# One graph network, one core: 52 equal blocks in place of 50 and a rest, selection of rows without the two scores, and another order at the start

## Chip, cores and metric

One core of a Trainium2 chip runs the whole program. The metric is the device time of one execution in microseconds (us), median of several runs. TensorE is PE in the views of the profile, VectorE is DVE, ScalarE is ACT, GpSimd is POOL, SyncE is SP.

## What is computed

The input is a graph of 12,500 nodes with 32 features and 412,500 directed edges, sorted by destination. Cut to what matters:

```python
# stage 0: a small network per edge, then the largest value per destination
h = relu(concat(x[src], x[dst], edge_attr) @ W1 + b1)
v = h @ W2 + b2
x = layernorm(x + maximum(segment_max(v, dst), x))
# three attention layers (2, 2 and 1 heads), each on the output of the one before
h = h_in @ W.T
a_s, a_d = (h * att_s).sum(-1), (h * att_d).sum(-1)      # two scores a node
logits = leaky_relu(a_s[src] + a_d[dst])
alpha = softmax of logits over the edges of one destination
out = segment_sum(alpha * h[src], dst) + bias
# at the end: x = layernorm(x + out of the third layer)
```

## The kernel before

Edges lie on 128 partitions, COLS = 3,223 on each, so a block is a stretch of columns j over all partitions: CB = 64 columns, NB = 50 blocks and a rest of TAIL = 23 columns. The program runs four stages one after the other over these blocks: stage 0 (the edge network), then the attention layers l = 0, 1, 2. Each block lies in one of two slots (k = 0, 1), so a slot is free for block b + 2 when block b is through with it.

**Two ways to fetch a row.** What a block needs of a source node, its row of a table, comes in two ways. Most columns are gathered by GpSimd, one indirect DMA of 128 rows a column (`gather_one`, L756): PG0 = CB - 12 = 52 columns a block in stage 0 (destination `ring`) and PG = CB - 18 = 46 in an attention layer (`ringg`). The others are selected by TensorE out of a copy of the table in SBUF. A node's number is split in three digits: partition p, and a column of the node grid as 7 groups of 14 (C2 = 7, C1 = 14). ScalarE builds one-hot matrices for two columns at a time (`turn0`, `turn`: seven Square, L1044 or L1144, and one Relu, L1049 or L1150). For one column TensorE then does 14 matmuls (7 groups, each value in two parts of the float; `tile0` L882, `fetch_block` L989), and VectorE multiplies the result by a one-hot of the third digit and sums over it (`product0` L1421 and `sum0` L1427; `columns` L1633 and L1637). A matmul has 14 x 32 = 448 columns in stage 0. In an attention layer a row of the table has two heads of HW = 18 numbers: a one, 16 features, and the score a_s; 17 of the 18 are selected, so a matmul has 14 x 2 x 17 = 476 columns. Two columns of a block make a pair: 9 pairs, 252 matmuls a block.

**Stage 0** (`block0` on TensorE and ScalarE). A block has 16 groups of 4 columns and runs in steps i = 0 to 17. Step i transposes group i (L903), multiplies group i - 1 by W1 (L914) and group i - 2 by W2 (L925). In steps 2 to 13 TensorE also does one of the 12 tiles of the next block. ScalarE copies the transposed group (L1063), does the Relu (L1071), empties the result (L1079), and in every second step from i = 0 makes a one-hot of the next block (`turn0`). TensorE waits at a block's start for its gathers, for `s_fill` and for all 12 selected columns (`s_row0`). GpSimd gathers block b + 2 once TensorE has transposed block b (`s_t`). VectorE spreads the destination's features by scans (`fill` L1437) and does the running maximum (`maxima` L1451) between the products of the 12 tiles. SyncE stores each block to `scan_d`.

**An attention layer.** GpSimd gathers block after block; for slot k it waits for the store of the block two before (`s_st[k]`). When the gathers of a block have landed, VectorE makes the logits (`blockg`, L1670 to L1680), ScalarE the exponentials, VectorE the weighted rows (L1691) and 34 scans (L1696), with `columns` of the next block between them, and the last one behind them. After the last block GpSimd reads `fix`, then each node's last row (`nd_all`), and scatters the new a_d to the edges (`ad_d`); then the next layer's gathers start.

**The start.** GpSimd gathers block 0's 52 columns, then 99 rows of destinations for a search (`fine`, L756, destination `digit_f`) once VectorE has `fine_i` (L1340), then block 1's 52 columns. VectorE counts (L1360 on) until L1373 gives `s_idx`. Then GpSimd scatters the node features to `xd_d` (98, L760) and reads `x0`; SyncE loads the spread features, VectorE fills, and TensorE starts block 0.

## Time and profile before

| what | value |
|---|---|
| time, median of 3 runs (lowest, highest) | 13555.56 us (13553.84, 13555.92) |
| time of the profiled execution | 13543.41 us |
| its span, first to last instruction | 13541.5 us |
| mean granted TensorE clock | 0.936 of full speed |
| stage 0, first transposes to the first read of its results | 459.7 to 3823.3 us |
| first attention layer, gathers | 4092.8 to 6998.4 us |

The span is one execution; PE busy counts matmuls only, GpSimd's busy time is that of the instructions that write a DMA's descriptors. A GpSimd row is followed by an idle time of 0.30 us that the view calls issue, which is there between any two of them. In a row of the timeline, idle time of the engine ahead of it stands in brackets with what ended it.

### The profile page before, as it was taken

The numbers are of one execution on the slowest core, as the hardware profiler recorded it, in microseconds if no ns is written. First come the engines' busy times: TensorE is split into PE (matmuls) and PEld (weight loads), VectorE is DVE, ScalarE is ACT, GpSimd is POOL, SyncE is SP. The second block draws the span as 40 slices with busy tenths as digits, with TensorE's granted clock in tenths as the row PEclk, the third lists the DMA queues.
The fourth block names the chain that finished last, engine by engine and source line by source line (L and its number), as shares of the span: only waits on it lengthen the run. The fifth ranks groups of instructions, "written<-read, shape, count | busy, mean of one in ns | idle before, by whom it ended". The sixth has DMA issues, their size and how long they took to land.

```text
span 13541.5 us, 178477 instructions
## 1 busy us (share of the span) xinstructions
PE 11600.2 (86%) x56329; PEld 9791.0 (72%) x56329; DVE 7162.8 (53%) x15368; ACT 8573.9 (63%) x15277; POOL 10036.3 (74%) x10563
## 2 busy tenths in 40 slices
PE   1699999999957999999955999999993899999993
PEld 1577777777736888888844888888872788888883
DVE  2344454444434555666543656555552555666554
ACT  0466666666635777777734777777762677777772
POOL 6577777777777777777777777777777777777776
PEclk9899999999978999999977999999996999999996
DMA  7233333333312222222221222222221222222221
GB/s 225 50 66 66 66 66 66 66 66 66 63 29 39 49 49 49 49 49 44 49 42 29 49 44 49 49 49 49 49 45 25 44 49 49 49 47 45 49 49 36
DMA packets 586440, 733.64 MB, mean 54 GB/s; under 512 B 279291, under 2 KB 499419, under 8 KB 553309
## 3 DMA queue, kind: packets, MB, share of 16 engines
q0 software_dynamic: 335584, 184.08, 12.3%
q1 hardware_dynamic: 210059, 492.06, 11.8%
q10 hardware_dynamic: 40688, 56.23, 1.2%
q8 instruction: 46, 0.75, 0.0%
q14 instruction: 63, 0.52, 0.0%
HBM read 428.25 MB, written 303.29 MB: 54 GB/s over the span
## 4 chain that ended last, share of the span: by engine, by line
POOL 46%; PE 29%; issue 17%; ACT 3%; DMA 2%; DVE 2%; POOLq 0%; ACTq 0%; SPq 0%; DVEq 0%
POOL ringg L756 39%; PE psum L882 13%; PE psum L989 7%; PE psum L925 4%; PE psum L914 3%; POOL nd_all L756 3%; POOL ad_d L760 2%; PE psum L903 2%; DMA scan_d<-ringg 1%; POOL ring L756 1%; ACT apart L1044 1%; ACT apart L1144 1%; POOL xd_d L760 1%; POOL digit_f L756 1%; DMA ringg<-table_d,index 1%
## 5 line engine op out<-in xcount | busy, mean ns | idle before, releaser
L989 PE MATMUL psum<-parts,onehot_t 128*128 128x476 f32 x37800 | 8328.2, 382 | 616.0 <-ACT onehot_t L1150 457.0
L989 PEld LDWEIGHTS psum<-parts,onehot_t 128*128 128x128 f32 x37800 | 7182.2, 190 | 1761.5 <-ACT onehot_t L1150 516.6
L756 POOL DMA_INDIRECT ringg<-table_d,index x6969 | 6599.2, 947 | 2123.5 <-issue 2121.4
L1144 ACT ACTIVATE apart<-keyb,iota_key 128x256 bf16<-128x256 f16 x9450 | 3902.2, 493 | 0.0
L1150 ACT ACTIVATE onehot_t<-apart,onesn 128x1792 fp32r<-128x1792 bf16 x1350 | 2422.7, 1795 | 1326.5 <-PE psum L989 1314.1
L756 POOL DMA_INDIRECT ring<-in_x,index x2623 | 2519.2, 960 | 978.3 <-issue 830.4
L1633 DVE TENSOR_TENSOR xt_sb<-psum,h_sb 128x952 f32<-128x952 f32 x1350 | 1537.8, 1139 | 1882.3 <-PE psum L989 1859.8
L882 PE MATMUL psum<-parts,onehot_t 128*128 128x448 f32 x8400 | 1915.7, 381 | 53.5 <-DVE parts L1406 53.5
L882 PEld LDWEIGHTS psum<-parts,onehot_t 128*128 128x128 f32 x8400 | 1605.5, 197 | 161.6 <-issue 54.0
L1637 DVE TENSOR_REDUCE ringg<-xt_sb 128x68 f32<-128x952 f32 x1350 | 1546.0, 1145 | 46.4
L1696 DVE TENSOR_TENSOR_SCAN ringg<-psum,sumc,ringg 128x64 f32<-128x64 f32 (+1 forms) x5202 | 1356.3, 330 | 5.5
L1421 DVE TENSOR_TENSOR picked<-psum,ringg 128x448 f32<-128x448 f32 x600 | 374.9, 625 | 1638.4 <-PE psum L882 1638.4
L1063 ACT ACTIVATE xt_sb<-psum 96x512 f32<-96x512 f32 x806 | 473.4, 588 | 1106.4 <-PE psum L903 1102.1
L1132 ACT ACTIVATE psum<-ex_in 128x256 f32<-128x256 f32 x153 | 59.1, 386 | 1509.1 <-DVE ex_in L1680 1509.1
L1670 DVE TENSOR_TENSOR lg<-ringg,adb 128x128 f32<-128x128 f32 x153 | 58.4, 382 | 1741.8 <-DMA ringg<-table_d,index 1697.3
L1044 ACT ACTIVATE apart<-keyb,iota_key 128x256 bf16<-128x256 f16 x2100 | 868.0, 498 | 139.0 <-DMA keyb<-keys_d 139.0
L914 PE MATMUL psum<-xt_sb,w_sb 96*64 96x256 f32 x3224 | 546.6, 419 | 207.4 <-ACT xt_sb L1063 207.4
L925 PEld LDWEIGHTS psum<-w_sb,h_sb 128*128 128x128 f32 x3224 | 440.0, 198 | 313.1 <-issue 304.5
L1437 DVE TENSOR_TENSOR_SCAN ring<-same,fillc,ringg 128x64 f32<-128x64 f32 (+1 forms) x1632 | 575.3, 353 | 139.2 <-DMA same<-flags_d 91.8
L903 PE MATMUL psum<-ident,ring 128*96 128x128 f32 x3224 | 480.0, 274 | 124.2 <-DVE ring L1437 105.8
L1049 ACT ACTIVATE onehot_t<-apart,onesn 128x1792 fp32r<-128x1792 bf16 x300 | 537.3, 1791 | 34.3 <-PE psum L882 6.2
L925 PE MATMUL psum<-w_sb,h_sb 128*128 128x64 f32 x3224 | 552.4, 296 | 0.0
(222 smaller groups left out, 4249.7 us busy)
## 6 DMA issues: line engine op xcount, KB each, us to landing
scan_d<-ringg SPq DMA_DIRECT2D x150, 1152.0 KB
ringg<-table_d,index POOLq DMA_INDIRECT x6969
keyb<-keys_d SPq DMA_DIRECT2D x150, 576.0 KB, 5.6
xd_d<-ringg ACTq DMA_DIRECT2D x1, 51568.0 KB, 155.8
ringg<-xd_d SPq DMA_DIRECT2D x50, 1024.0 KB, 4.9
scan_d<-nd_all SPq DMA_DIRECT2D x50, 1024.0 KB, 4.3
ring<-in_edge_attr SPq DMA_DIRECT2D x49, 1024.0 KB
ring<-in_x,index POOLq DMA_INDIRECT x2623
```

The costliest lines, as they stand in the source:

```text
L756: pool.indirect_dma_start(out=rows, out_offset=None, in_=table, in_offset=bass.IndirectOffsetOnAxis(ap=index, axis=0)).then_inc(signal, 16)
L882: last = pe.matmul(sel0_ps[t % 2], onehot_t[:, (k * KP0 + t // 2) % RT, c, t % 2 * P:(t % 2 + 1) * P], parts0[:, part, c * C1 * D:(c + 1) ...
L903: last = pe.transpose(t_ps[i % 2][0:3 * D, q * P:(q + 1) * P], slot0[k][:, GW * i + j, :], ident[:, :])
L914: last = pe.matmul(h_ps[g % 2][h * HID:(h + 1) * HID, 0:2 * P], w1_sb[:, :], xt_sb[0:3 * D, g % 2, 2 * h * P:2 * (h + 1) * P], start=True, ...
L925: last = pe.matmul(v_ps[m % 2][:, j:j + 2, :], h_sb[:, g % 2, q * P:(q + 1) * P], w2_sb[:, :], start=True, stop=True)
L989: last = pe.matmul(sel_ps[i % RS][:, t, :], onehot_t[:, (k0 + i) % RT, c, t * P:(t + 1) * P], parts[:, part, c * C1 * FG:(c + 1) * C1 * FG ...
L1044: last = act.activation(apart[:, (k * KP0 + q) % RE, c, :], keys, ACT.Square, bias=iota_key[:, c:c + 1])
L1144: last = act.activation(apart[:, i % RE, c, :], keys, ACT.Square, bias=iota_key[:, c:c + 1])
L1150: act.activation(onehot_t[:, (k0 + i) % RT, :, :], apart[:, i % RE, :, :], ACT.Relu, scale=-1.0, bias=onesn[:, 0:1]).then_inc(s_ohc, 1)
L1633: tt(picked, prod, onehot_c1[:, k, 2 * i:2 * i + 2, :].unsqueeze(2).broadcast_to([P, 2, FG, C1]), ALU.mult).then_inc(s_pick, 1)
L1637: dve.reduce_sum(rows[:, :, 1:HW], picked.rearrange("p a (h k) c -> p (a h) k c", h=2), X).then_inc(s_row, 1)
L1696: last = dve.tensor_tensor_scan(rows[:, :, c], ex[:, 0, h, 0:n], rows[:, :, c], sumc[:, c:c + 1], ALU.mult, ALU.add)
```

## The change

There are now CB = 62 columns a block, COLS = 3,224 = 52 x 62, and no rest: NB = 52. The counts of selected columns stay 12 and 18, so GpSimd gathers PG0 = 50 and PG = 44 columns a block. Groups of 4 are still 16 a block (WIDE = 64; the last is half empty). In the attention layers TensorE selects only the 16 features of each head (448 columns a matmul); VectorE makes the score of the 18 selected columns of a block out of their features and `att_s`, which ScalarE's queue loads (three more small DMAs): `scores`. In stage 0 tiles are done in steps 0, 1, 3, 4, ... 15, 16 and one-hots in steps 1, 4, ... 16, the last two of them for the block after the next; the wait for the selected columns moves from a block's start to step 12. At the start GpSimd does 40 gathers of block 0, `fine`, the other 10, the scatters to `xd_d` and `x0`, and only then block 1. The zeros that fill `xd_d` go out in runs of 8 rows in place of 11.

```diff
...
-    COLS = -(-E // P)
+    CB = 62
+    COLS = -(-E // (P * CB)) * CB
     EP = P * COLS
     REAL = E - (P - 1) * COLS
     NCOL = -(-N // P)
     NP = P * NCOL
     NREAL = N - (P - 1) * NCOL
-    CB = 64
     NB = COLS // CB
-    TAIL = COLS - NB * CB
     ROUNDS = NB // 2
-    assert NB == 2 * ROUNDS and 0 < TAIL and REAL > (NB - 1) * CB and REAL < NB * CB
+    WB = REAL // CB
+    assert NB == 2 * ROUNDS and REAL > 0 and 4 < WB < NB
     assert 0 < NREAL < NCOL and EP + NP < 1 << 24
     GW = 4
-    GB = CB // GW
-    GT = -(-TAIL // GW)
+    GB = -(-CB // GW)
+    WIDE = GB * GW
...
+    LATE0 = 10
+    TILE_STEPS = [i for i in range(3 * KP0) if i % 3 < 2]
...
-    FG = 2 * (HW - 1)
+    FK = HW - 2
+    FG = 2 * FK
...
+        att_ps = psum[:, 512:512 + D]
+        scored = nd_all[:, 0:KG * D].rearrange("p (j f) -> p j f", f=D)
...
-            fetch(0, 0, PG0, 0, None, None, 0)
+            pool.wait_ge(s_index, 1)
+            pool.sem_inc(s_begun, 1)
+            for j in range(PG0 - LATE0):
+                gather_one(slot0[0][:, j, 0:D], x, index[:, 0, j:j + 1], s_xs[0])
             pool.wait_ge(s_rows, 1)
             pool.wait_ge(s_dstd, 32)
             for c in range(NV):
                 gather_one(fine[:, c, :], dst_d.rearrange("p (i w) -> (p i) w", w=W), fine_i[:, c:c + 1], s_fine)
-            fetch(1, CB, PG0, 1, 16 * PG0, None, CB)
...
+            for j in range(PG0 - LATE0, PG0):
+                gather_one(slot0[0][:, j, 0:D], x, index[:, 0, j:j + 1], s_xs[0])
...
+            fetch(1, CB, PG0, 1, 16 * PG0, None, CB)
...
-            fetch(1, (NB - 1) * CB, PG0, NB - 1, ROUNDS * 16 * PG0, (NB - 2) * GB, TAIL)
-            fetch(0, NB * CB, TAIL, NB, None, (NB - 1) * GB, 0)
-            pool.wait_ge(s_st0[0], 16 * (ROUNDS + 1))
+            fetch(1, (NB - 1) * CB, PG0, NB - 1, None, (NB - 2) * GB, 0)
+            pool.wait_ge(s_st0[0], 16 * ROUNDS)
...
-                gather(table_d, 0, TAIL, lambda j: slotg[0][:, j, :], s_g[l][0])
-                pool.wait_ge(s_st[0], loaded(l, 0, 16 * (ROUNDS + 1)))
...
-                if n == CB:
-                    pe.wait_ge(s_row0, blocks * KG0 + KG0)
                 for i in range(groups + 2):
+                    if i == PG0 // GW and n == CB:
+                        pe.wait_ge(s_row0, blocks * KG0 + KG0)
...
-                    if n1 is not None and 0 <= i - 2 < KG0:
-                        tile0(n1, p1, 1 - k, i - 2)
+                    if n1 is not None and i in TILE_STEPS:
+                        tile0(n1, p1, 1 - k, TILE_STEPS.index(i))
...
-                    if p1 is not None and i % 2 == 0 and i // 2 < KP0:
-                        turn0(p1, 1 - k, i // 2, use1)
+                    if i % 3 == 1 and i // 3 < KP0 - 2 and p1 is not None:
+                        turn0(p1, 1 - k, 2 + i // 3, None)
+                    if i % 3 == 1 and KP0 - 2 <= i // 3 < KP0 and p2 is not None:
+                        turn0(p2, k, i // 3 - (KP0 - 2), use2)
...
-                        dve.reduce_sum(rows[:, :, 1:HW], picked.rearrange("p a (h k) c -> p (a h) k c", h=2),
+                        dve.reduce_sum(rows[:, :, 1:HW - 1], picked.rearrange("p a (h k) c -> p (a h) k c", h=2),
                                        X).then_inc(s_row, 1)
+                heads_s = gat[l][1].shape[0]
+                SCORES = [2 if g[1].shape[0] == 2 else 3 for g in gat]
+                def scores(blocks, k, selected):
+                    base = sum(SCORES[:l]) * NB + (blocks - l * NB) * SCORES[l]
+                    dve.wait_ge(s_row, selected)
+                    rows = slotg[k][:, PG:CB, :].rearrange("p j (h k) -> p j h k", h=2)[:, :, :, 1:HW - 1]
+                    tt(scored.rearrange("p j (h k) -> p j h k", h=2), rows,
+                       att_ps.rearrange("p (h k) -> p h k", h=2).unsqueeze(1).broadcast_to([P, KG, 2, FK]),
+                       ALU.mult).then_inc(s_score, 1)
+                    dve.wait_ge(s_score, base + 1)
+                    if heads_s == 2:
+                        dve.reduce_sum(slotg[k][:, PG:CB, HW - 1:ROW:HW], scored.rearrange("p j (h k) -> p j h k", h=2),
+                                       X).then_inc(s_score, 1)
+                    else:
+                        dve.reduce_sum(slotg[k][:, PG:CB, HW - 1], scored, X).then_inc(s_score, 1)
+                        dve.wait_ge(s_score, base + 2)
+                        dve.tensor_copy(slotg[k][:, PG:CB, ROW - 1], slotg[k][:, PG:CB, HW - 1]).then_inc(s_score, 1)
...
-                    if rows_in is not None:
-                        dve.wait_ge(s_row, rows_in)
+                    if scored_in is not None:
+                        dve.wait_ge(s_score, sum(SCORES[:l]) * NB + (scored_in - l * NB) * SCORES[l])
...
+                    scores(r * 2 + (done + k + 1), 1 - k, n1 + KP)
...
```

GpSimd's program at the start, before, in its order (`ring<-in_x` are gathers of stage 0, `digit_f` is `fine`, L756 and L760 are the helpers):

```order
L753 COPY index<-src_i 128x64 x2
L756 DMA ring<-in_x,index 128x32 x52
L756 DMA digit_f<-dst_d,fine_i 128x57 x99
L756 DMA ring<-in_x,index 128x32 x4
L753 COPY index<-src_i 128x64
L756 DMA ring<-in_x,index 128x32 x48
L760 DMA xd_d<-x,start_i 425088x32 x98
L756 DMA x<-in_x,dst_i 128x32
```

and with the change:

```order
L761 COPY index<-src_i 128x62 x2
L764 DMA ring<-in_x,index 128x32 x40
L764 DMA digit_f<-dst_d,fine_i 128x57 x99
L764 DMA ring<-in_x,index 128x32 x10
L768 DMA xd_d<-x,start_i 425216x32 x98
L764 DMA x<-in_x,dst_i 128x32
L764 DMA ring<-in_x,index 128x32 x4
L761 COPY index<-src_i 128x62
L764 DMA ring<-in_x,index 128x32 x46
```

The scatters to `xd_d` now stand ahead of block 1's gathers, and behind 50 gathers of block 0, of which 10 follow `digit_f`.

TensorE's program at a boundary between two blocks of stage 0, before (L882 are tiles, L903 transposes, L914 and L925 the two products):

```order
L925 MATMUL psum<-w_sb,h_sb 128x64 x2
L903 MATMUL psum<-ident,ring 96x128 x4
L914 MATMUL psum<-xt_sb,w_sb 64x256 x2
L925 MATMUL psum<-w_sb,h_sb 128x64 x2
L914 MATMUL psum<-xt_sb,w_sb 64x256 x2
L925 MATMUL psum<-w_sb,h_sb 128x64 x4
L903 MATMUL psum<-ident,ring 96x128 x8
L914 MATMUL psum<-xt_sb,w_sb 64x256 x2
L903 MATMUL psum<-ident,ring 96x128 x4
L914 MATMUL psum<-xt_sb,w_sb 64x256 x2
L925 MATMUL psum<-w_sb,h_sb 128x64 x2
L882 MATMUL psum<-parts_50,onehot_t 128x448 x14
```

and with the change (L891, L912, L923 and L934 are the same four):

```order
L934 MATMUL psum<-w_sb,h_sb 128x64 x2
L891 MATMUL psum<-parts_50,onehot_t 128x448 x14
L934 MATMUL psum<-w_sb,h_sb 128x64 x2
L912 MATMUL psum<-ident,ring 96x128 x4
L891 MATMUL psum<-parts_50,onehot_t 128x448 x14
L912 MATMUL psum<-ident,ring 96x128 x4
L923 MATMUL psum<-xt_sb,w_sb 64x256 x2
L891 MATMUL psum<-parts_50,onehot_t 128x448 x14
L912 MATMUL psum<-ident,ring 96x128 x4
L923 MATMUL psum<-xt_sb,w_sb 64x256 x2
L934 MATMUL psum<-w_sb,h_sb 128x64 x2
```

Before, the last steps of a block and the first two of the next have no tile; now a tile stands in the last step but one, and in the first and the second of the next block.

VectorE's program behind the scans of a block in an attention layer, before (L1633 and L1637 are the last pair of the next block):

```order
L1696 SCALAR_TENSOR_TENSOR ringg<-psum,sumc,ringg 128x64 x4
L1700 COPY mx<-mx 128x2
L1701 COPY sumc<-ringg 128x36
L1633 TENSOR_TENSOR xt_sb<-psum,h_sb 128x952
L1637 TENSOR_REDUCE ringg<-xt_sb 128x4x17
```

and with the change, from the last four scans on:

```order
L1731 SCALAR_TENSOR_TENSOR ringg<-psum,sumc,ringg 128x62 x4
L1694 REGISTER_ALU
L1735 COPY mx<-mx 128x2
L1736 COPY sumc<-ringg 128x36
L1643 REGISTER_ALU
L1648 TENSOR_TENSOR xt_sb<-psum,h_sb 128x896
L1652 TENSOR_REDUCE ringg<-xt_sb 128x4x16
L1663 TENSOR_TENSOR nd_all<-ringg,psum 128x576
L1666 REGISTER_ALU
L1668 TENSOR_REDUCE ringg<-nd_all 128x36
```

Behind the last pair there are now one product and one sum (L1663 and L1668, `scores`); nothing is put between the logits and the scans.

## Rows read from the trace of the kernel before

**Rows 1.** The page: busy time of each engine.

```profile
PE 11600.2 (86%) x56329; PEld 9791.0 (72%) x56329; DVE 7162.8 (53%) x15368; ACT 8573.9 (63%) x15277; POOL 10036.3 (74%) x10563
```

**Rows 2.** Windows: busy us (count) of each engine, PEclk, DMA, GB/s.

```profile
800.00:3600.00 2800.00, 2617.27 (x14929) 2083.59 (x14930) 1388.59 (x3773) 1883.52 (x3492) 2065.99 (x2202) 0.95 0.31 66
4100.00:7100.00 3000.00, 2704.39 (x12271) 2331.28 (x12270) 1721.76 (x3407) 2028.21 (x3551) 2254.36 (x2381) 0.95 0.23 47
```

**Rows 3.** By line, GpSimd, 800 to 3600 us: busy, mean ns | idle.

```profile
L756 POOL DMA_INDIRECT ring<-in_x,index x2161 | 2056.3, 952 | 734.0 <-issue 677.4 <-PE psum L903 56.5
```

**Rows 4.** Timeline, TensorE, one step of a block of stage 0.

```profile
2023.37 0.60 PE L903 MATMUL psum<-ident,ring 128*96 128x128 f32 x4
2024.95 3.05 PE L882 MATMUL psum<-parts,onehot_t 128*128 128x448 f32 x14
2027.84 0.60 PE L903 MATMUL psum<-ident,ring 128*96 128x128 f32 x4
```

**Rows 5.** Timeline, ScalarE and TensorE at the start of such a block.

```profile
2012.53 2.89 ACT L1044 ACTIVATE apart<-keyb,iota_key 128x256 bf16<-128x256 f16 x7
2017.85 0.88 PE L914 MATMUL psum<-xt_sb,w_sb 96*64 96x256 f32 x4 [3.94 <-ACT xt_sb L1063]
```

**Rows 6.** Windows, TensorE just after that start.

```profile
2018.00:2020.00 2.00, 2.00 (x9) 0.53 1.06 137
```

**Rows 7.** By tile, GpSimd: ns min/median/max, first and last start in us.

```profile
L756 POOL DMA_INDIRECT digit_f<-dst_d,fine_i x99: 940/944/953, 113.2 to 235.6; - x99
L760 POOL DMA_INDIRECT xd_d<-x,start_i x98: 965/969/6001, 306.9 to 436.9; - x98
```

**Rows 8.** Timeline, VectorE before 254 us.

```profile
99.51 0.21 DVE L1340 CAST fine_i<-ringg 128x99 int32<-128x99 f32 x1
...
238.11 2.12 DVE L1360 TENSOR_TENSOR nd_all<-digit_f,nd_all 128x1881 f32<-128x1881 f32 x1 [131.17 <-DMA digit_f<-dst_d,fine_i]
...
253.51 0.21 DVE L1373 CAST end_i<-nt 128x98 int32<-128x98 f32 x1
```

**Rows 9.** Timeline, TensorE: first transposes of block 0, and of block 49.

```profile
459.74 1.91 PE L903 MATMUL psum<-ident,ring 128*96 128x128 f32 x8 [105.78 <-DVE ring L1437]
...
3762.79 1.04 PE L903 MATMUL psum<-ident,ring 128*96 128x128 f32 x8
```

**Rows 10.** Timeline, VectorE, end of stage 0.

```profile
3789.95 7.94 DVE L1451 TENSOR_TENSOR_SCAN nd_all<-reset,maxc,nd_all 128x64 f32<-128x64 f32 x32 [10.85 <-ACT nd_all L1079]
```

**Rows 11.** Timeline, GpSimd, end of stage 0.

```profile
3823.30 0.94 POOL L756 DMA_INDIRECT fix<-scan_d,fe_i  x1 [23.35 <-DMA scan_d<-nd_all]
```

**Rows 12.** By tile, GpSimd in the first attention layer.

```profile
L756 POOL DMA_INDIRECT ringg<-table_d,index x2323: 940/944/1187, 4092.8 to 6997.5; - x194
```

**Rows 13.** Timeline, VectorE: the products of two pairs in a row.

```profile
4519.10 1.15 DVE L1633 TENSOR_TENSOR xt_sb<-psum,h_sb 128x952 f32<-128x952 f32 x1 [2.32 <-PE psum L989]
4525.15 1.15 DVE L1633 TENSOR_TENSOR xt_sb<-psum,h_sb 128x952 f32<-128x952 f32 x1 [2.49 <-PE psum L989]
```

**Rows 14.** The page: groups of lines, and a DMA (us to landing last).

```profile
L756 POOL DMA_INDIRECT ringg<-table_d,index x6969 | 6599.2, 947 | 2123.5 <-issue 2121.4
L1637 DVE TENSOR_REDUCE ringg<-xt_sb 128x68 f32<-128x952 f32 x1350 | 1546.0, 1145 | 46.4
scan_d<-nd_all SPq DMA_DIRECT2D x50, 1024.0 KB, 4.3
```

**Rows 15.** Timeline, VectorE, end of the first attention layer.

```profile
6971.24 0.38 DVE L1670 TENSOR_TENSOR lg<-ringg,adb 128x128 f32<-128x128 f32 x1 [17.11 <-DMA ringg<-table_d,index]
...
6984.92 0.17 DVE L1701 COPY sumc<-ringg 128x36 f32<-128x36 f32 x1
...
6999.91 0.23 DVE L1670 TENSOR_TENSOR lg<-ringg,adb 128x46 f32<-128x46 f32 x1 [14.82 <-issue]
```

**Rows 16.** Timeline, GpSimd, end of the first attention layer.

```profile
7011.49 0.94 POOL L756 DMA_INDIRECT fix<-scan_d,fe_i  x1 [13.06 <-DMA scan_d<-ringg]
```

**Rows 17.** Timeline, VectorE: a block of that layer begins.

```profile
4555.00 0.39 DVE L1670 TENSOR_TENSOR lg<-ringg,adb 128x128 f32<-128x128 f32 x1 [9.41 <-DMA ringg<-table_d,index]
```

More of the change, by code:

```diff
@@ L57, in gnn_program @@
     PG0 = CB - KG0
+    LATE0 = 10
+    TILE_STEPS = [i for i in range(3 * KP0) if i % 3 < 2]
+    assert len(TILE_STEPS) == KG0 and 3 * KP0 <= GB + 2
     VG = 4
@@ L82, in gnn_program @@
     AHEAD = 4
[L83 removed]
+    ZW = 496
+    ZR = 8
     assert EARLY == 2 and NV % 3 == 0 and all(c0 % 4 == 0 for c0, _ in QUARTERS)
[L85 to L86 removed]
+    assert COLS % ZR == 0 and 2 * COLS == 13 * ZW and ZR * D <= ZW
+    LOADS = 7 + 3 * 7
     SLOPES = [0.01, 0.2, 0.2]
@@ L587, in _ @@
                 compared(1 - b, b + 1)
-            with sp.Fori(1, ROUNDS - 2) as r:
+            with sp.Fori(1, WB // 2 - 1) as r:
                 for k in range(2):
@@ L655, in _ @@
                     load_ad(k, k * CB, CB)
-                done = l * (NB + 1)
+                done = l * NB
                 def store_sum(k, j0, n, blocks):
@@ L683, in _ @@
                 for k in range(2):
-                    one_round(k, (NB - 2 + k) * CB, ROUNDS * 16 * PG, done + NB - 1 + k, TAIL if k == 0 else 0)
-                store_sum(NB % 2, NB * CB, TAIL, done + NB + 1)
+                    one_round(k, (NB - 2 + k) * CB, ROUNDS * 16 * PG, done + NB - 1 + k, 0)
             sp.wait_ge(s_fin, len(QUARTERS))
@@ L940, in _ @@
                            r * (2 * KG0) + (k + 1) * KG0, r * (2 * KP0) + (k + 1) * KP0)
-            block0(0, ROUNDS * 16 * PG0, ROUNDS * 16, (NB - 2) * GB, NB - 2, CB, (NB - 1) * KG0, (NB - 1) * KP0)
-            block0(1, ROUNDS * 16 * PG0, (ROUNDS - 1) * 16 + 48, (NB - 1) * GB, NB - 1, CB)
-            block0(0, ROUNDS * 16 * PG0 + 16 * TAIL, ROUNDS * 16 + 32, NB * GB, NB, TAIL)
+            attrs = [WB // 2 * 16] * 2
+            for b in range(WB // 2 * 2, NB):
+                k = b % 2
+                attrs[k] += 16 if b < WB else 48 if b * CB < REAL else 32
+                block0(k, (b // 2 + 1) * (16 * PG0), attrs[k], b * GB, b, CB,
+                       (b + 1) * KG0 if b + 1 < NB else None, (b + 1) * KP0 if b + 1 < NB else None)
             def tails(n):
@@ L1087, in _ @@
                 turn0(0, 0, q, 16)
-            block0(0, None, 0, CB, None, KP0, 16)
-            block0(1, GB, 1, CB, None, 2 * KP0, 32)
+            for q in range(2):
+                turn0(KP0, 1, q, 16)
+            block0(0, None, 0, CB, None, KP0, 2 * KP0, 32)
+            block0(1, GB, 1, CB, None, 2 * KP0, 3 * KP0, 32)
             with act.Fori(1, ROUNDS - 1) as r:
@@ L1127, in _ @@
                 copy_nodes(l, len(QUARTERS) - 1)
-                done = l * (NB + 1)
+                done = l * NB
                 def exps(blocks, n):
@@ L1172, in _ @@
                 exps(done + NB, CB)
-                exps(done + NB + 1, TAIL)
                 act.wait_ge(s_tein, l + 1)
@@ L1298, in _ @@
                 dve.engine_nop().then_inc(s_sorted, 1)
+            for k in range(2):
+                mark(dve.memset(slot0[k][:, CB:WIDE, :], 0.0))
             mark(dve.memset(coarse_up, 0.0))
@@ L1603, in _ @@
                 dve.wait_ge(s_v, count[0])
-                done = l * (NB + 1)
+                done = l * NB
                 PIECES = 1
                 STEPS = 5 + PIECES
-                assert CB % PIECES == 0 and -(-TAIL // -(-TAIL // PIECES)) == PIECES
+                assert -(-CB // -(-CB // PIECES)) == PIECES
                 SPACE = 5
@@ L1718, in _ @@
                 dve.engine_nop().then_inc(s_parts, 1)
+                link(dve.tensor_copy(att_ps, att_sb[:, l, :]))
                 dve.memset(slotg[0][:, PG:CB, 0:ROW:HW], 1.0)
                 columns(first, 0, range(KP))
+                scores(done, 0, first + KP)
                 spread_ad(0, CB, 16, done, first=True)
```

91 lines of the change are left out of this document (43 added, 48 removed).

## The prediction

> **What bounds the kernel now.** I read the page first. TensorE is busy 86% of the span, GpSimd 74% [rows 1]; but between any two of GpSimd's gathers lie 0.30 us in which nothing else can run, so that 6,969 gathers of the attention layers take 6599.2 + 2123.5 us, 1.252 us each [rows 14]. Two engines are near full, and which one sets the pace has to be read stage by stage, from the windows [rows 2].
>
> In an attention layer it is GpSimd. Its 2,323 gathers start from 4092.8 to 6997.5 us, 1.251 us apart all the way [rows 12], and of the idle time ahead of them 2121.4 of 2123.5 us are that issue time [rows 14]: no store, index or slot is ever waited for. A block is 46 x 1.251 = 57.5 us. VectorE begins each block only when its gathers land, after 9.4 us idle [rows 17]. TensorE is close behind: a pair comes every 6.05 us [rows 13], 9 pairs are 54.4 us.
>
> In stage 0 TensorE starts block 0 at 459.74 and block 49 at 3762.79 us [rows 9]: 3303.05 / 49 = 67.41 us a block. GpSimd's 52 gathers need 52 x (0.952 + 0.303) = 65.3 us and an index copy of some 0.4; it waits for TensorE's transposes [rows 3]. TensorE's own sum is less: a step with a tile is 4.47 us (2023.37 to 2027.84), without one 1.58 (2023.37 to 2024.95), so a tile 2.89 [rows 4]. The rest is lost at the block's start: ScalarE goes into a one-hot (seven Squares, 2.89 us, and a Relu) ahead of the second transposed group, TensorE stands 3.94 us [rows 5], and then runs at a granted clock of 0.53, near the lower of its levels (1.2 and 2.4 GHz), in the next 2 us [rows 6]; over the stage the clock is 0.95 [rows 2].
>
> **The change, part by part.** The sum is made against the profiled span of 13541.5 us; that execution took 13543.4, the median is 13555.6, 12 more, and I carry the change in us over to the median.
>
> *Start.* GpSimd's path to block 0 was 52 gathers, `fine`, block 1's 52 gathers, 98 scatters, `x0`. Now `fine` can start after 40 gathers, but no earlier than VectorE's `fine_i`, which ends at 99.7 [rows 8]: at about 100.1 instead of 113.2 [rows 7]. From there `fine` takes 123.3 us as before, to 223.4; the 10 late gathers, 12.5 us, end at 236. VectorE counts from 1.6 us after the last `fine` for 15.6 us (238.11 to 253.7) [rows 8]: `s_idx` at 240.7. That is now the last condition, where before it was hidden behind block 1's gathers. The scatters start at 240.9 in place of 306.9 [rows 7]: -66.0 us. Behind them nothing changes (436.9 to 459.74 for the last scatter, `x0`, SyncE's loads, the fill) [rows 7, 9], so block 0 starts at 393.7. One gather of this stretch may hold the queue for a few us, as one scatter did with 6.0 [rows 7]; I bound the gain by 60 and 66. Block 1's 50 gathers (62.7 us) now run from about 373 to 436, and block 1 is not due before 393.7 + 63 = 457: covered, and it would cost what it is late beyond these 21 us.
>
> *Stage 0, a block.* TensorE does the same 16 groups and 12 tiles, although the block has 2 columns fewer. All 18 steps: 12 x 2.89 = 34.7, and 16 x 1.58 = 25.3, together 60.0 us if it never waits. Each third step has no tile and comes behind ScalarE's one-hot. From the start of step 3q + 1: transposes and first product out of the 1.58 us, with the small Relu behind them, end at about 1.6 us, seven Squares 2.89 later at 4.5; the one-hot's Relu also needs the tile of this step (4.6); it and the next copy take 2.4 us more (2015.42 to 2017.85) [rows 5], so that the copy is there at 7.0. TensorE is through with this step at 4.47, with the step without tile at 6.1, transposes till 6.7, and then needs that copy: 0.4 us of waiting, 6 times, and 0.5 more where ScalarE also empties a result (i = 10). So TensorE needs 60.0 + 2.9 = 62.9. At the block's start there is a tile under way and the wait for the selected columns has gone to step 12, so the 3.94 us fall away, and with them the low clock behind them. GpSimd needs 50 x 1.255 + 0.4 = 63.1. With two engines this near to each other I take 63.3, and 62.9 to 64.5 as its range. VectorE is busy for 50% of this stage [rows 2]: covered. 52 blocks have 51 starts: 51 x 63.3 = 3228.3 against 3303.05: -74.8 us.
>
> *End of stage 0.* Before, block 49 (without tiles) was through after 27 us, but the rest of 23 columns waited for its own gathers, and `fix` came 60.5 us after block 49's start [rows 9, 11]. Now the last block is the last: 27.2 us to its scans (3762.79 to 3789.95), 8.1 for them [rows 10], and a store of 4.3 [rows 14] with its issue: 40.0 us. -20.5 us.
>
> *Attention layers, GpSimd.* 52 x 44 = 2,288 gathers against 2,323 [rows 12]: 35 x 1.251 = 43.8 us a layer, 131.4 in all, since GpSimd sets the pace.
>
> *Attention layers, TensorE.* 448 for 476 columns: a matmul takes 2.89 / 14 = 0.206 us for 448 [rows 4], 6.05 / 28 = 0.216 for 476 [rows 13], so 9 pairs are 9 x 28 x 0.206 = 52.0 against 54.4 us, in a block of 55.0: as much room as before. This edit by itself gives nothing in the sum; without it TensorE, at 54.4 us plus its start behind the logits, would set the pace of the shorter block.
>
> *Attention layers, VectorE.* `scores` has not run yet. Its product has 576 elements a partition: between 0.39 us for 128 [rows 17] and 1.15 for 952 [rows 13]; its sum likewise below 1.15 [rows 14]. I take 1.6 us for both, up to 2.3, and 0.2 for a copy in the last layer. Against it 9 products and sums are 6% shorter. It stands behind the last pair and ahead of the wait for the gathers, where VectorE is idle for 9.4 us [rows 17]: nothing. Without that cover it would be 156 x 1.6 = 250 us.
>
> *End of a layer.* Before, block 49 was worked off (13.85 us, 6971.24 to 6985.09) beneath the rest's gathers, and `fix` waited 13.06 us for the rest [rows 15, 16]. Now it waits for a whole block: 1.5 us until it has landed, 13.6 of work, about 4.7 for a store of 1152 KB less 3%, where 1024 KB take 4.3 [rows 14, 15]: 19.9. +6.8, three times: +20.5 us. Three more small DMAs at the start and the other form of the zeros are hidden: nothing waits for them before 240 us.
>
> Sum: -66.0 - 74.8 - 20.5 - 131.4 + 20.5 = -272.2 us. Span 13269.3; against the median 13555.6 - 272.2 = 13283.
>
> **Weighed against the trace.** Of 2,323 gathers of a layer the median took 944 ns and the longest 1187 [rows 12], though VectorE worked for 57% of that time [rows 2]: none was held for as long as a VectorE instruction of 1 to 2 us beneath it. The Trainium skill, "SBUF — State Buffer", section "A bandwidth-pool intuition that's wrong", says that a two-port instruction of VectorE locks GpSimd out of the port by which it writes descriptors until it ends. By it each copy or product added could stop a gather for its whole length.
>
> **Rivals.**
>
> *A block of stage 0 stays long.* If TensorE still waits at each block's start (for `fill`, or for ScalarE, now with two one-hots ahead), a block stays between 65.5 and 67.4 us: +112 to +209, so 13396 to 13493. For it speaks that the hand-made walk leaves only 0.2 us between two engines; against it that a tile now stands on both sides of the boundary.
>
> *The start gains nothing*, because something else holds block 0 (the zeros must have landed, keys, SyncE's queue): up to +66, 13349. Against it: all tiles of block 0 were done over 100 us before its start, which waited 105.78 us for VectorE's fill alone [rows 9].
>
> *VectorE's new work holds GpSimd up.* If each product and sum of `scores` stops the gathers for its 1.6 us, 156 x 1.6 = +250: 13533, within 0.2% of now. The rule above is this one; the rows of the trace speak against it.
>
> *Slower: TensorE and VectorE set the layers' pace.* Work goes in a ring: gathers land, logits, exponential, one-hot, pairs, scans, store, gathers of the same slot. If this ring, and not GpSimd, is what makes 57.5 us, a shorter gather block leaves it at 57.5: 156 x (57.5 - 55.0) = +390, 13673, slower. It decides from 55.0 + 272 / 156 = 56.7 us a block on. For it: TensorE is 90% busy in the layer and its clock 0.95 [rows 2]. Against: GpSimd never waits [rows 14], and the pairs get shorter by as much as the block.
>
> **How the numbers follow.** The forecast has 0.66, the long block of stage 0 0.19, the start without gain 0.04, the held gathers 0.03, the slower case 0.06, a smaller mishap of the same sign as the forecast 0.02. A measurement of this kernel can tell about 0.2%, 27 us, from no change. Faster 0.91, same 0.03, slower 0.06. The forecast's own range: 62.9 to 64.5 us a block gives -20 to +61, the start +6, the ends of layers 10 either way: 13255 to 13350. To hold the time 8 times in 10 it has to reach into the first rival: 13240 to 13430.
>
> **What would show it.** Block 0's first transposes near 394 us; 63 to 64.5 us between blocks, with PEclk at 1.00 across the boundary; GpSimd's gathers of a layer 1.251 us apart, 2,288 of them in 2862 us; `scores` near 1.6 us with idle time behind it; `fix` waiting about 20 us. It is wrong if GpSimd shows waits for stores in a layer, if gathers grow beside `scores`, or if TensorE's longest wait is still at a block's start.

## The result, and the profile after

The changed kernel takes 13233.11 us (median; 13230.99 to 13234.89), the kernel before beside it 13555.02: ratio 0.9763, 95% interval 0.9746 to 0.9779, so 2.4% faster. The forecast was 13283, and its range ended at 13240: the sign was right, the gain was 50 us larger than forecast, and the range missed it by 7. The profiled execution took 13233.13 us, its span is 13231.4 against 13541.5: 310.1 us less, where the sum said 272.2.

The page after, busy time by engine, and the groups that answer to [rows 14]:

```profile
PE 11460.5 (87%) x58489; PEld 10130.9 (77%) x58489; DVE 7430.2 (56%) x16114; ACT 8848.7 (67%) x15866; POOL 9892.4 (75%) x10436
...
L764 POOL DMA_INDIRECT ringg<-table_d,index x6864 | 6484.7, 945 | 2091.7 <-issue 2085.0
```

Windows of the kernel after, in stage 0 and in the first attention layer; columns as in [rows 2]:

```profile
800.00:3600.00 2800.00, 2694.10 (x16042) 2140.31 (x16041) 1479.41 (x4050) 1963.34 (x3733) 2128.76 (x2266) 1.00 0.35 68
3900.00:6700.00 2800.00, 2609.99 (x12514) 2397.85 (x12515) 1728.53 (x3448) 2074.46 (x3633) 2117.36 (x2241) 0.96 0.20 48
```

TensorE is 96% busy in stage 0 at a granted clock of 1.00 (before 93% at 0.95). Block 0's and block 51's first transposes (timeline, TensorE):

```profile
397.32 1.06 PE L912 MATMUL psum<-ident,ring 128*96 128x128 f32 x4 [54.56 <-DVE ring L1454]
...
3603.99 1.08 PE L912 MATMUL psum<-ident,ring 128*96 128x128 f32 x8 [0.22 <-DMA ring<-in_x,index]
```

That is (3603.99 - 397.32) / 51 = 62.88 us a block. What TensorE waited for from 800 to 3600 us (in total, times, longest), and GpSimd's gathers by tile with the idle time before them:

```profile
PE psum L923 <- ACT xt_sb L1076: 105.1, 222, 0.7
```

```profile
L764 POOL DMA_INDIRECT ring<-in_x,index x2223: 940/944/1325, 799.9 to 3599.0; - x186
its engine sat idle before it (us, times) until:
  issue: 656.7, 2175
  DMA ring<-in_x,index: 13.1, 43
  PE psum L912: 1.5, 5
```

TensorE's only other waits in that window are two for gathers, 0.6 us together; no wait is longer than 0.7 us. GpSimd, which stood 56.5 us for TensorE in the same window before [rows 3], stands 1.5.

The start on GpSimd, by tile (`digit_f` is `fine`) and in the timeline:

```profile
L764 POOL DMA_INDIRECT digit_f<-dst_d,fine_i x99: 940/944/5447, 98.0 to 224.8; - x99
```

```profile
L768 POOL DMA_INDIRECT xd_d<-x,start_i x98: 965/969/6008, 243.8 to 374.9; - x98
```

The ends of stage 0 and of the first layer (timeline, GpSimd), and that layer's gathers by tile:

```profile
3643.92 0.94 POOL L764 DMA_INDIRECT fix<-scan_d,fe_i  x1 [41.36 <-DMA scan_d<-nd_all]
...
6791.73 0.94 POOL L764 DMA_INDIRECT fix<-scan_d,fe_i  x1 [20.25 <-DMA scan_d<-ringg]
```

```profile
L764 POOL DMA_INDIRECT ringg<-table_d,index x2288: 940/944/1089, 3912.4 to 6770.5; - x191
```

`scores` in the timeline of VectorE. It stands behind the last pair of a block; one pair of the block after follows, and then VectorE is idle for 11.09 us until the gathers land.

```profile
4556.82 0.75 DVE L1663 TENSOR_TENSOR nd_all<-ringg,psum 128x576 f32<-128x576 f32 x1
4557.60 0.75 DVE L1668 TENSOR_REDUCE ringg<-nd_all 128x36 f32<-128x576 f32 x1
...
4573.53 0.38 DVE L1705 TENSOR_TENSOR lg<-ringg,adb 128x124 f32<-128x124 f32 x1 [11.09 <-DMA ringg<-table_d,index]
```

Where the 310.1 us came from, both columns against the span of 13541.5:

| part | forecast | measured |
|---|---|---|
| start, to block 0 (459.74 to 397.32) | -66.0 | -62.4 |
| stage 0, block 0 to the last block | -74.8 | -96.4 |
| end of stage 0, to `fix` (60.5 to 39.9) | -20.5 | -20.6 |
| gathers of three layers (8721.7 to 8575.4) | -131.4 | -146.3 |
| ends of three layers (13.1 to about 20.2) | +20.5 | +21.4 |
| between stages and behind the last | 0 | -5.9 |

Against the medians the miss is 12 us larger: the profiled execution of before, 13543.4, lay at the low end of its spread. In the later comparisons the kernel before had medians of 13545.37 to 13549.07, so 312 to 316 us is as good a figure for the gain as the 322 of the first. The kernel after was timed in the first comparison alone; a difference to it below some 10 us, as much as the median of the kernel before moved between comparisons, says little by itself and is read from the traces.

### The profile page after: what moved, and what is told of

The parts are those of the page before. It is cut to its first block, busy times and chain, and to the rows that moved or that the text cites. A ratio compares the mean times of both kernels' runs of the same rounds, so it can differ in the third digit from the quotient of the medians.

```text
span 13231.4 us, 185135 instructions
## 1 busy us (share of the span) xinstructions
PE 11460.5 (87%) x58489; PEld 10130.9 (77%) x58489; DVE 7430.2 (56%) x16114; ACT 8848.7 (67%) x15866; POOL 9892.4 (75%) x10436
## 4 chain that ended last, share of the span: by engine, by line
POOL 36%; PE 32%; issue 17%; ACT 6%; DMA 4%; DVE 3%; ACTq 0%; POOLq 0%; DVEq 0%; SPq 0%
POOL ringg L764 29%; PE psum L1001 15%; PE psum L891 11%; POOL nd_all L764 3%; PE psum L923 3%; DMA scan_d<-ringg 2%; POOL ad_d L768 2%; PE psum L934 2%; ACT apart L1057 2%; ACT apart L1160 2%; DMA ringg<-table_d,index 1%; ACT xt_sb L1076 1%; PE psum L912 1%; ACT onehot_t L1166 1%; DVE ringg L1731 1%
## 5 line engine op out<-in xcount | busy, mean ns | idle before, releaser
L1001 PE MATMUL psum<-parts,onehot_t 128*128 128x448 f32 x39312 | 8203.5, 371 | 683.6 <-ACT onehot_t L1166 515.6
L1001 PEld LDWEIGHTS psum<-parts,onehot_t 128*128 128x128 f32 x39312 | 7535.8, 192 | 1350.9 <-ACT onehot_t L1166 573.0
L764 POOL DMA_INDIRECT ringg<-table_d,index x6864 | 6484.7, 945 | 2091.7 <-issue 2085.0
L1160 ACT ACTIVATE apart<-keyb,iota_key 128x256 bf16<-128x256 f16 x9828 | 4055.7, 494 | 0.0
L1166 ACT ACTIVATE onehot_t<-apart,onesn 128x1792 fp32r<-128x1792 bf16 x1404 | 2520.0, 1795 | 1038.3 <-PE psum L1001 1024.5
L1648 DVE TENSOR_TENSOR xt_sb<-psum,h_sb 128x896 f32<-128x896 f32 x1404 | 1518.1, 1081 | 1596.6 <-PE psum L1001 1576.5
L891 PE MATMUL psum<-parts,onehot_t 128*128 128x448 f32 x8736 | 1912.8, 370 | 51.6 <-DVE parts L1423 51.6
L891 PEld LDWEIGHTS psum<-parts,onehot_t 128*128 128x128 f32 x8736 | 1598.1, 189 | 172.2 <-issue 60.9
L1652 DVE TENSOR_REDUCE ringg<-xt_sb 128x64 f32<-128x896 f32 x1404 | 1525.1, 1086 | 47.8
L1731 DVE TENSOR_TENSOR_SCAN ringg<-psum,sumc,ringg 128x62 f32<-128x62 f32 x5304 | 1371.3, 327 | 5.5
L1148 ACT ACTIVATE psum<-ex_in 128x248 f32<-128x248 f32 x156 | 59.6, 382 | 1403.4 <-DVE ex_in L1715 1403.4
L1057 ACT ACTIVATE apart<-keyb,iota_key 128x256 bf16<-128x256 f16 x2184 | 903.2, 498 | 108.0 <-DMA keyb<-keys_d 108.0
L934 PEld LDWEIGHTS psum<-w_sb,h_sb 128*128 128x128 f32 x3328 | 437.6, 190 | 301.5 <-issue 202.4
L923 PE MATMUL psum<-xt_sb,w_sb 96*64 96x256 f32 x3328 | 542.7, 405 | 120.6 <-ACT xt_sb L1076 120.6
L1454 DVE TENSOR_TENSOR_SCAN ring<-same,fillc,ringg 128x62 f32<-128x62 f32 x1664 | 581.7, 350 | 90.3 <-DMA same<-flags_d 40.8
L1062 ACT ACTIVATE onehot_t<-apart,onesn 128x1792 fp32r<-128x1792 bf16 x312 | 559.0, 1792 | 61.4 <-PE psum L891 50.4
L912 PE MATMUL psum<-ident,ring 128*96 128x128 f32 x3328 | 499.6, 273 | 55.5 <-DVE ring L1454 54.6
L934 PE MATMUL psum<-w_sb,h_sb 128*128 128x64 f32 x3328 | 542.3, 285 | 0.0
```

The source lines that it names most:

```text
L764: pool.indirect_dma_start(out=rows, out_offset=None, in_=table, in_offset=bass.IndirectOffsetOnAxis(ap=index, axis=0)).then_inc(signal, 16)
L891: last = pe.matmul(sel0_ps[t % 2], onehot_t[:, (k * KP0 + t // 2) % RT, c, t % 2 * P:(t % 2 + 1) * P], parts0[:, part, c * C1 * D:(c + 1) ...
L912: last = pe.transpose(t_ps[i % 2][0:3 * D, q * P:(q + 1) * P], slot0[k][:, GW * i + j, :], ident[:, :])
L923: last = pe.matmul(h_ps[g % 2][h * HID:(h + 1) * HID, 0:2 * P], w1_sb[:, :], xt_sb[0:3 * D, g % 2, 2 * h * P:2 * (h + 1) * P], start=True, ...
L934: last = pe.matmul(v_ps[m % 2][:, j:j + 2, :], h_sb[:, g % 2, q * P:(q + 1) * P], w2_sb[:, :], start=True, stop=True)
L1001: last = pe.matmul(sel_ps[i % RS][:, t, :], onehot_t[:, (k0 + i) % RT, c, t * P:(t + 1) * P], parts[:, part, c * C1 * FG:(c + 1) * C1 * FG ...
```

## Experiments

**The start's order alone, in the kernel before (b_order).**

```diff
-            fetch(0, 0, PG0, 0, None, None, 0)
+            for j in range(PG0 - LATE0):
+                gather_one(slot0[0][:, j, 0:D], x, index[:, 0, j:j + 1], s_xs[0])
...
-            fetch(1, CB, PG0, 1, 16 * PG0, None, CB)
+            for j in range(PG0 - LATE0, PG0):
+                gather_one(slot0[0][:, j, 0:D], x, index[:, 0, j:j + 1], s_xs[0])
...
+            fetch(1, CB, PG0, 1, 16 * PG0, None, CB)
```

> The kernel before with the new order at the start alone (40 gathers of block 0, the search rows, 12 gathers, the scatters, then block 1). Theory 'each stage goes at the pace of its fuller engine, and the parts add': block 0 starts at 397 us in place of 459.7, as in the changed kernel, a block of stage 0 stays at 67.4 us, the whole is 62 us faster (13493). Rival 'the later gathers of block 1 take it back': no gain, since GpSimd is only 2.3 us a block ahead of TensorE.

Measured: 13490.01 us against 13549.07, ratio 0.9958 (0.9941 to 0.9974), -59; block 0 begins at 399.88, 59.9 us sooner. The start's term stands by itself.

**The old start order in the kernel after (a_oldorder)**, the same edit backwards.

> The kernel after with the start order of the kernel before (52-column order: all of block 0's gathers, fine, block 1's gathers, scatters); everything else as after. Theory (the order moves the start alone, and the parts add): block 0 starts at 397.3 + 60 to 63 us, the rest unchanged, total +60 to +63: 13293 to 13296. Rival (part of the start's gain came from the 52 blocks or the zeros, and the rest pays it back later): below +40 us.

Measured: 13293.8 us, +60.7 over after, where block 0 begins at 454.32, 57.0 us later and not the 60 to 63 of the theory. The rival (below +40) falls: the order gives nearly the same in both kernels. The other 5.4 us of the start's 62.4 are not the order's: four gathers fewer stand ahead of the scatters, an estimated 5.0 us at 1.25 us each.

**Tiles and one-hots spread, in the kernel before (b_spread).**

```diff
-                    if n1 is not None and 0 <= i - 2 < KG0:
-                        tile0(n1, p1, 1 - k, i - 2)
+                    if n1 is not None and i in TILE_STEPS:
+                        tile0(n1, p1, 1 - k, TILE_STEPS.index(i))
```

and with it the one-hots in steps 1, 4, ... 16 and the wait for the selected columns in step 12, as in the change.

> The kernel before with the tiles and one-hots of stage 0 spread alone (blocks of 64 columns, 52 gathers). Theory: GpSimd sets the pace once TensorE no longer stands at a block's start, 52 x 1.253 + 0.1 = 65.3 us a block in place of 67.4, -103 us (13452), and the clock is 1.00 in the stage. Rival 'TensorE's own pace was what made 62.9': 62.9 us a block, -220 us. Rival 'tile order is worth nothing': 67.4.

Measured: 13448.44 us, ratio 0.9927 (0.9911 to 0.9944), -101. The first transposes of block 0 and of block 49 are 3198.3 us apart, 65.27 a block: GpSimd's 65.3. The clock in this stage is 0.99. TensorE now stands for the gathers, from 800 to 3600 us (waits):

```profile
PE psum L915 <- ACT xt_sb L1064: 101.0, 214, 0.7
PE psum L904 <- DMA ring<-in_x,index: 85.8, 43, 2.7
```

**The kernel after with the old place of tiles, one-hots and wait (a_nospread)**, that edit backwards.

> The changed kernel with the tiles and one-hots of stage 0 where they were before (steps 2 to 13, every second step; the selected columns waited for at the start). Theory: TensorE sets the pace again with its 3.9 us wait and low clock at each start, 66 to 67.4 us a block, 51 x 3 to 4.5 = +160 to +230 us (13390 to 13460). Rival 'the shorter blocks came from fewer gathers': 62.9 us a block, no change from 13233.

Measured: 13477.78 us, +245 over after, above the theory's 230. A block is 67.6 us, although it has two columns fewer than before, and there are two blocks more: from block 0 to the last block it is 3448 us, where before it was 3303. Fewer columns a block are thus a loss in stage 0 while TensorE sets its pace. At the block's start TensorE stands for ScalarE's copy again (timeline), and the 2 us behind have the low clock (windows):

```profile
2022.21 0.64 PE L912 MATMUL psum<-ident,ring 128*96 128x128 f32 x4
2026.81 1.12 PE L923 MATMUL psum<-xt_sb,w_sb 96*64 96x256 f32 x4 [3.96 <-ACT xt_sb L1076]
```

```profile
2026.80:2028.80 2.00, 1.99 (x9) 0.50 1.39 134
```

So spreading is worth 101 us where GpSimd's 52 gathers follow at 65.3, and 245 where 50 let it be used to the end. This is the one pair of edits whose gains clearly don't add.

**44 of the 50 gathers in stage 0 (a_stage0_44).** Edit: `PG0` by `PG0 - 6` in GpSimd's loops and in the waits for them.

> The changed kernel with 44 of each block's 50 gathers of stage 0 left out or kept so (6 columns a block are not gathered; part of the computation is left out). It shows TensorE's own pace with spread tiles: the walk of the prediction gives 62.9 us a block, so no change. If GpSimd alone made 62.88 us, the pace falls, to between 60.0 (TensorE never waits) and 62.5, that is up to -150 us.

Six columns a block are not gathered, so the results are not those of the program. Measured in one execution: 13232.8 us; (3602.00 - 397.28) / 51 = 62.84 us a block. TensorE's own pace is 62.84, and with all its gathers the stage runs 0.04 us slower than that, no more than kernels differ that leave stage 0 as it is (62.86 in a_oldorder, 62.99 in a_double). GpSimd now waits, and nothing is won (GpSimd's waits, 800 to 3600 us):

```profile
POOL ring L765 <- PE psum L913: 158.5, 21, 7.8
```

**Scores on VectorE, 448 columns a matmul, in the kernel before (b_score).**

```diff
-    FG = 2 * (HW - 1)
+    FK = HW - 2
+    FG = 2 * FK
...
+                    scores(r * 2 + (done + k + 1), 1 - k, n1 + KP)
```

> The kernel before with the scores made by VectorE and 448 columns a matmul (blocks of 64). Theory: nothing, within 10 us, since GpSimd's 46 gathers of 1.251 us set the layers' pace before and after; TensorE only gets idle time, 2.4 us a block. Rival 'the ring through TensorE sets the pace': 2.4 us x 150 = -360 us. Rival 'VectorE's two instructions cost': +1.6 us x 150 = +240.

Measured: 13528.01 us (10 runs), ratio 0.9985 (0.9976 to 0.9995), -21: the median is outside the theory's 10, while the interval reaches from 7 to 33 us. The traces settle it: the layers' gathers take 8707.7 us in place of 8721.7, 14.0 less. The page has for them, against 6599.2 us in [rows 14]:

```profile
L761 POOL DMA_INDIRECT ringg<-table_d,index x6969 | 6584.9, 945 | 2123.7 <-issue 2116.7
```

**The kernel after with the scores selected by TensorE, 476 columns (a_score476)**, that edit backwards.

> The changed kernel with TensorE selecting the scores as before (476 columns a matmul, no product and sum of VectorE for them), blocks of 62. Theory of the prediction: TensorE, at 9 pairs x 6.05 = 54.4 us plus about 2 of low clock and its start behind the logits, sets the pace in place of GpSimd's 55.0: 56.5 to 57.5 us a block, +230 to +390 us (13470 to 13620). Rival 'GpSimd sets it anyway': within 15 us of 13233.

Measured: 13243.67 us, +10.6 over after; 55.01 to 55.10 us from one block's logits to the next, where it is 54.95 to 54.99 after. GpSimd still waits for nothing: the three layers' gathers are busy for 6495.9 us in place of 6484.7, 11.2 us of the 15.4 by which the profiled executions differ. What this edit costs is thus longer gathers and not TensorE's pace, as what b_score gained was shorter ones. TensorE's idle time is down to 0.4 us a block (2.4 after). Window of the first layer:

```profile
3900.00:6700.00 2800.00, 2708.35 (x12481) 2339.82 (x12481) 1700.38 (x3342) 2070.19 (x3624) 2118.90 (x2236) 0.99 0.22 48
```

So 252 matmuls of 476 columns fit into a block of 55.0 us: about (55.05 - 0.4) / 252 = 0.217 us each.

**38 of the 44 gathers in the layers (a_layers_38).** Edit: `PG` by `PG - 6` in the same way.

> The changed kernel with 38 of the 44 gathers of a block in the attention layers (6 columns a block are not gathered; part of the computation is left out). GpSimd then needs 47.5 us a block, so the layers show the pace of the ring through TensorE and VectorE. Theory: 52.0 us of pairs plus waits, 52.5 to 54, that is -150 to -390 us: GpSimd set the pace, with 1 to 2.5 us of room. Rival 'the ring already sets it': 54.9 us a block, no change beyond the ends.

Here too six columns a block are not gathered, and the results are not those of the program. Measured in one execution: 12571.18 us; a block is 50.96 us, 662 us less in all, well beyond the -390 at most that was expected. TensorE does not stand still (the matmuls of a stretch in one piece, timeline; window of the layer), and GpSimd waits some 170 us a layer:

```profile
4499.67 20.58 PE L1002 MATMUL psum<-parts,onehot_t 128*128 128x448 f32 x101
```

```profile
3950.00:6500.00 2550.00, 2529.10 (x12499) 2344.49 (x12500) 1739.10 (x3444) 2071.35 (x3635) 1804.96 (x1910) 1.00 0.23 51
```

50.96 / 252 = 0.2022 us is the matmul of 448 columns at full clock without waits. The ring of logits, one-hot, pairs and scans can go at 50.96 us; GpSimd alone makes 55.0.

**Blocks of 60 columns (a_blocks_60)**, which should trade a longer stage 0 for shorter layers.

```diff
-    CB = 62
+    CB = 60
...
-    ZW = 496
+    ZW = 540
```

> The kernel after with 54 blocks of 60 columns in place of 52 of 62 (48 gathered and 12 selected in stage 0, 42 and 18 in a layer; the groups of 4 are 15 a block and stage 0 has 17 steps). Theory (TensorE alone sets stage 0's pace and GpSimd alone the layers', down to TensorE's own 50.96 us a block): stage 0 loses one group a block, 1.58 us, so 61.3 us a block and 53 x 61.3 = 3249 against 3207 us, +42; a layer has 54 x 42 = 2268 gathers of 1.2494 us, 2834 against 2858.5 us, three times -25 = -74; together -33 us, 13200. Rival: TensorE and VectorE already take part in the layers' pace near 52.5 us a block, so that the layers gain less than half of it and stage 0's loss stays: 13233 to 13270, no change to slower. Second rival: stage 0 follows GpSimd (48 x 1.255 + 0.4 = 60.6 us a block, 53 of them 3212): -69 us, 13164.

Measured: 13232.63 us, the time of after, and so neither theory whole. The layers win 67 us of the 74 (2837.4, 2839.1 and 2832.0 us each); over 0.944 us each their gathers spend 13.1 us, 8 more than after, which is about what they lack of the 74. Stage 0 takes (3671.46 - 401.58) / 53 = 61.70 us a block in place of 61.3 and loses 63 in place of 42, since TensorE waits more for ScalarE's copies:

```profile
PE psum L923 <- ACT xt_sb L1076: 127.1, 227, 0.8
```

**A second product and sum beside `scores` (a_double).** Its results are read by nobody.

> The changed kernel with one more product and one more sum of the same size beside each of the scores' (results unused). Theory: they lie in VectorE's idle time before the gathers land, 0 within 10 us, and gathers stay 1.249 us apart. Rival 'VectorE's work holds GpSimd's descriptors up': +1.2 to +1.6 us a block, +190 to +250 us.

Measured: 13237.45 us, +4: 1.5 us more a block on VectorE are hidden.

**One operand of the product in SBUF (a_att_sbuf).** The long gathers of the start (below) asked for this one.

```diff
                     tt(scored.rearrange("p j (h k) -> p j h k", h=2), rows,
-                       att_ps.rearrange("p (h k) -> p h k", h=2).unsqueeze(1).broadcast_to([P, KG, 2, FK]),
+                       att_sb[:, l, :].rearrange("p (h k) -> p h k", h=2).unsqueeze(1).broadcast_to([P, KG, 2, FK]),
```

> The kernel after with one operand of the product in scores read from SBUF (att_sb) in place of its copy in PSUM, so that the product (0.75 us, 156 times) touches SBUF alone. Theory (VectorE holds GpSimd's descriptor writing up while it runs such an instruction, and not where it reads PSUM; at the start a gather that met one ended 0.8 us behind the instruction's end): a gather that begins just behind the product's start lasts up to 0.75 - 0.12 = 0.63 us longer, 1.57 us in all; 156 of them at the most +98 us, and if gathers fall evenly on it some +30: 13245 to 13330, with tens of gathers above 1.2 us (now none is over 1.19). Rival (the operand's place means nothing, the long gathers of the start have another cause): 13233 within 5 us, no gather over 1.2 us.

Measured: 13277.66 us (13276.19 to 13278.98), +44.6 over after. The product takes the same 0.76 us, but gathers last up to 1.54 us. Timeline of VectorE, then of GpSimd:

```profile
4065.62 0.76 DVE L1663 TENSOR_TENSOR nd_all<-ringg,att_sb 128x576 f32<-128x576 f32 x1
4066.41 0.75 DVE L1668 TENSOR_REDUCE ringg<-nd_all 128x36 f32<-128x576 f32 x1
```

```profile
4064.47 0.95 POOL L764 DMA_INDIRECT ringg<-table_d,index  x1 [0.30 <-issue]
4065.73 1.47 POOL L764 DMA_INDIRECT ringg<-table_d,index  x1 [0.30 <-issue]
4067.50 0.95 POOL L764 DMA_INDIRECT ringg<-table_d,index  x1 [0.31 <-issue]
```

The gather begins 0.11 us behind the product and ends 0.82 us behind its end. It is so throughout: 106 gathers of this kernel begin 0.05 to 0.60 us behind the start of such a product, and each ends 0.81 to 0.83 us behind the product's end. The 82 that begin up to 1 us ahead of the product take at most 0.95 us. In the kernel after, with the operand in PSUM, no gather that begins under the product takes more. The gathers of the three layers are busy for 6526.0 us in place of 6484.7, 41.3 more of the 44.6:

```profile
L764 POOL DMA_INDIRECT ringg<-table_d,index x6864 | 6526.0, 951 | 2091.2 <-issue 2077.2 <-DMA scan_d<-ringg 14.0
```

**The same for both products of a_double (a_double_sbuf).**

> The kernel a_double (a second product and a second sum beside scores, whose results nobody reads) with both products' operand in SBUF. Theory of a_att_sbuf: two such products a block, so about twice the addition of a_att_sbuf, with a second group of long gathers: +25 to +196 us over after. Rival (the operand's place means nothing): the time of a_double, 13237 within 10 us.

Measured: 13289.32 us, +56 over after and +52 over a_double. The theory's direction holds; its doubling does not: the second product, right behind the first, brings 12 us more, of which a_double has 4 with its operands in PSUM.

## Why the prediction was right, and where not

*What bounds each stage* was read rightly. GpSimd sets the layers: with fewer gathers they go at 50.96 us a block. In stage 0 the loss at the block's start, the wait of 3.9 us and the low clock behind it, was real and is what spreading takes away: a_nospread brings both back, with 4.7 us a block.

*Start.* -62.4 for -66.0, within its bounds. `fine` began at 98.0, 2 us sooner than forecast, and took 127.8 us in place of 123.3, since its first gather took 5.45 us. VectorE's count took 15.7 us for the 15.6 forecast and therefore ended at 243.0 in place of 240.7, and the scatters behind it began at 243.8 in place of 240.9. Three of the ten late gathers were held as well (up to 2.75 us), but the last of the ten ended at 242.6, ahead of the count. The forecast had held gathers only as a bound and none in its value.

*Stage 0, a block*: the term that missed most. Forecast 63.3, measured 62.88; times 51 that is 21.6 us. The walk for TensorE gave 62.9 and a_stage0_44 shows 62.84. Two steps failed, each worth some 0.2 us a block. GpSimd's 63.1 counted 0.4 us for the index copy on top of the gathers; timeline of GpSimd in the kernel after:

```profile
2032.70 0.96 POOL L764 DMA_INDIRECT ring<-in_x,index  x1 [0.30 <-issue]
2033.66 0.25 POOL L761 COPY index<-src_i 128x62 int32 x1
2034.07 0.97 POOL L764 DMA_INDIRECT ring<-in_x,index  x1 [0.16 <-issue]
```

Between the two gathers lie 0.41 us, 0.11 more than without a copy, so that GpSimd needs some 62.8 us (50 / 52 of b_spread's 65.27). And on top of the larger of the two, two engines within 0.2 us of each other were charged 0.2 us for being near; they cost each other 0.04 at most. The range of 62.9 to 64.5 for a block reached hardly below the value, and the block landed on its lower end.

*End of stage 0* and *ends of the layers* came out as worked out (-20.6 and +21.4 for -20.5 and +20.5). The -5.9 us between the stages had no term, and their cause was not followed.

*Attention layers, GpSimd*: 35 gathers fewer a layer were priced rightly, but at an unchanged 1.251 us. The rest became shorter as well: over 0.944 us each, the 6,969 gathers of before spent 6599.2 - 6969 x 0.944 = 20.4 us, those after 6484.7 - 6864 x 0.944 = 5.0. The 15 us between are the whole miss of this term. b_score (6584.9, so 6.2 us) brings most of it without any other edit, and a_score476 (16.2 us) takes most of it back. The extra time stands in gathers of over 1 us, 159 before and 52 after. Every one of them overlaps a scan, an operation of two inputs or a copy on VectorE without an operand in PSUM; of all gathers 747 and 771 do so, a ninth.

*Attention layers, TensorE.* "Without it TensorE ... would set the pace of the shorter block" was wrong. 9 pairs of 476 columns, 54.4 us, fit into 55.0, and the start behind the logits did not come on top; the block gets 0.05 to 0.11 us longer, 10.6 us in the whole, and that by longer gathers. Replacing the scores' columns is thus the smallest part of the gain and was needed for none of the others.

*Attention layers, VectorE.* `scores` takes 0.75 + 0.75 = 1.5 us for the 1.6 forecast, and a_double shows that twice of it is hidden.

*Weighed against the trace.* The prediction took from rows of the layers that VectorE doesn't hold gathers up. It was right for the new work of this change and too general. The layers of before had 159 gathers of over 1 us (the longest of [rows 12] took 1187 ns for a median of 944), and a_att_sbuf shows that `scores` is harmless because its product reads PSUM. The sentence "By it each copy or product added could stop a gather for its whole length" also carries the rule ahead of it further than its words go, which are on two-port instructions. The rival of the held gathers, +250, was priced as if each gather were held for the whole 1.6 us; with the operand in SBUF it is +45.

*The slower case* (a ring of TensorE and VectorE at 57.5 us) is refuted by the 55.0 us after and the 50.96 of a_layers_38.

*The range.* Its low side reached 43 us below the forecast, but only 30 of them had a term (20 for the block of stage 0, 10 for the ends of the layers); the rest was added without one. Added straight, its terms also give 13253 to 13360 and not 13255 to 13350. It had no term for the pitch of the gathers (15 us), none for the base (the profiled execution was 12 us under the median), and carried the favourable end of a block at only 0.4 us. The three together are what it missed.

## What to carry to other kernels

Read the pace of each engine for itself, stage by stage, and take the larger; an addition for their nearness needs a row that shows it; then give the price of one gather a range as well when thousands of them are on the path. Edits to two engines that bound the same stage can be worth far more together than alone: here the spreading gives 101 us alone and 245 with the shorter blocks, which without it lose in stage 0. And where GpSimd issues gathers without a pause, an operand in PSUM is worth more than it looks: moving it to SBUF cost 45 us without making its own instruction slower.
